# Graph attention with experts on 8 cores: all expert remainders on VectorE, roundings on ScalarE, layer 2 evicted by one VectorE instruction

**Profile.** One profiled execution on the slowest core, in us unless ns is written; L12 is line 12 of the kernel. 1 busy time (PEld: TensorE's weight loads), 2 busy tenths in 40 slices (PEclk: granted clock), 3 DMA queues, 4 the chain that ended last, 5 costly groups with the idle time before them and its releaser, 6 DMA issues.

```text
span 120.4 us, 1827 instructions; the slowest of 8 cores (117.5 to 120.4 us)
## 1 busy us (share of the span) xinstructions
PE 94.0 (78%) x525; PEld 75.4 (63%) x525; DVE 104.3 (87%) x282; ACT 75.4 (63%) x124; POOL 75.0 (62%) x67
## 2 busy tenths in 40 slices
PE   4973856799878797879659995999779499994970
PEld 4863545689667776768639974788347178853630
DVE  0295799999999989999997579799999999999771
ACT  4103455969757996798356493899485747776620
POOL 3646573989895989697499337008675565555500
PEclk9998699999999999999986999999999959997699
DMA  3799999998749000000000000000000000020002
GB/s 95 178 301 301 329 332 331 322 322 286 208 182 320 26 8 0 0 3 0 0 0 0 5 0 0 0 0 0 0 5 0 0 3 0 0 87 3 0 0 87
DMA packets 3194, 11.25 MB, mean 93 GB/s; under 512 B 360, under 2 KB 496, under 8 KB 3056
## 3 DMA queue, kind: packets, MB, share of 16 engines
q1 hardware_dynamic: 3184, 11.13, 28.9%
HBM read 10.61 MB, written 0.52 MB: 92 GB/s over the span
## 4 chain that ended last, share of the span: by engine, by line
DVE 49%; PE 20%; issue 19%; ACT 4%; DMA 4%; DVEq 0%; SPq 0%; ACTq 0%
DVE a_g L717 15%; PE bank L850 5%; DVE score L649 5%; PE bank L878 5%; DVE a_hi L706 5%; DMA x_t<-x_pairs 4%; DVE w_hi L699 3%; DVE n_stats L589 3%; DVE y_out L601 3%; PE bank L853 2%; DVE xn L689 2%; PE bank L927 2%; ACT slope_part L455 2%; DVE x L666 2%; PE bank L924 2%
## 5 line engine op out<-in xcount | busy, mean ns | idle before, releaser
L434 POOL TENSOR_TENSOR a_lo<-a_g,a_hi 128x512 fp32r<-128x512 f32 x14 | 20.7, 1491 | 19.4 <-ACT a_hi L439 19.4
L717 DVE TENSOR_TENSOR a_g<-a,route_b 128x512 f32<-128x512 f32 x16 | 20.3, 1291 | 0.8 <-ACT a L503 0.8
L362 POOL TENSOR_TENSOR n_rstd<-n_var,minus_half 128x8 f32<-128x8 f32 x8 | 13.1, 1639 | 9.8 <-DVE n_var L596 9.8
L878 PE MATMUL bank<-probsT,xs 128*128 128x128 f32 x128 | 16.1, 279 | 3.8 <-ACT probsT L439 3.8
L878 PEld LDWEIGHTS bank<-probsT,xs 128*128 128x128 f32 x128 | 15.0, 192 | 5.1 <-issue 5.0
L439 ACT ACTIVATE a_hi<-a_g 128x512 fp32r<-128x512 f32 x16 | 9.9, 629 | 11.3 <-DVE a_g L717 10.6
L927 PE MATMUL bank<-a_lo,w_hi 128*128 128x512 f32 x32 | 14.2, 445 | 2.2 <-DVE a_lo L709 1.6
L850 PE MATMUL bank<-ident,r_kept 128*128 128x128 f32 x64 | 9.5, 296 | 8.2 <-DVE r_kept L641 5.4
L924 PE MATMUL bank<-a_hi,w_hi 128*128 128x512 f32 x32 | 14.4, 449 | 1.9 <-DVE a_hi L706 1.9
L369 POOL TENSOR_TENSOR xs<-x_t,n_rstd 128x1024 f32<-128x1024 f32 x8 | 15.3, 1916 | 0.0
L464 ACT ACTIVATE probs<-score,neg_max 128x1024 f32<-128x1024 f32 x8 | 9.2, 1148 | 8.8 <-DVE neg_max L654 8.8
(11 more groups left out here) (110 smaller groups left out, 207.2 us busy)
## 6 DMA issues: line engine op xcount, KB each, us to landing
adj_t<-adj SPq DMA_DIRECT2D x8, 512.0 KB, 8.7
x_t<-x_pairs SPq DMA_DIRECT2D x7, 512.0 KB, 8.3
w_raw<-weights SPq DMA_DIRECT2D x1, 1536.0 KB, 17.0
x_t<-x_pairs SPq DMA_DIRECT2D x2, 256.0 KB, 4.8
own<-x_own SPq DMA_DIRECT2D x1, 512.0 KB, 10.7
out_T<-y_out SPq DMA_DIRECT2D x2, 256.0 KB, 2.1
small<-smalls SPq DMA_DIRECT2D x1, 113.0 KB, 2.6
bo_sb<-bo SPq DMA_DIRECT2D x1, 4.0 KB
```

Of the source, the lines that this page charges most:

```text
L434: tt(a2_lo[:, k % 3], a2_g[:, k % G_SLOTS], a2_hi[:, k % 3].bitcast(F32), ALU.subtract).then_inc(lo2_ready["pool"], 1)
L717: v.tensor_tensor(a2_g[:, k % G_SLOTS].rearrange("p (b f) -> p b f", f=P), a2[:, k % A2_SLOTS].rearrange("p (b f) -> p b f", f=P), route_b ...
L878: last = mm(attT_ps, xs[:, b % XS_SLOTS, t], probsT[:, b % 2, t * P:(t + 1) * P], start=(t == 0), stop=(t == T - 1))
```

**Old kernel.**

| | before |
|---|---|
| time, median of 3 | 122.72 us (122.68 to 123.23) |
| span of the profiled execution, slowest core | 120.4 us |
| VectorE (DVE) busy | 104.3 us, 87% |
| TensorE (PE) busy | 94.0 us, 78% |
| ScalarE (ACT) busy | 75.4 us, 63% |
| GpSimd (POOL) busy | 75.0 us, 62% |
| chain that ended last | DVE 49%, PE 20%, issue 19%, ACT 4%, DMA 4% |
| gate product, line 717 | 16, mean 1291 ns |
| second remainder on GpSimd, line 434 | 14, mean 1491 ns |
| first remainder on VectorE, line 709 | 16, mean 881 ns |
| second rounding on ScalarE, line 439 | 16, mean 629 ns |
| granted TensorE clock, windows 95:100, 100:105, 110:115 | 0.66, 1.00, 0.67 |

**Computes.**

```
x  = x + attention(layernorm(x), adj, W, a)        # (8, 1024, 128), masked softmax over 1024 nodes
n  = layernorm(x)
w  = softmax(mean(n, axis=0) @ Wr + br)            # gate: (1024, 8), one row for each node
h  = relu(bn1(n @ W1[e] + b1[e]))                  # for each of 8 experts, all widths 128
h  = relu(bn2(h @ W2[e] + b2[e]))                  # bn(h) = g*(h - m)*rsqrt(v + 1e-3) + b
y  = h @ Wo[e] + bo[e]
out = x + sum over e of w[node, e] * y[e]
```

**Change tried.** The batch norm of layer 2 is rearranged. Its scale s2 is multiplied into W2 on the chip: s2 is spread over partitions with eight transposes, and VectorE forms the product before W2 is split. What is left of layer 2's eviction is max(z, -t2) times the gate, one `scalar_tensor_tensor` of VectorE that reads PSUM; the missing +t2 goes through Wo once for each expert and is added to bo. Units 0 to 5 still get their relu from ScalarE, and the VectorE instruction only adds -t2 there. ScalarE does the first rounding as well as the second; VectorE does both remainders; GpSimd has no work in the expert layers, and makes all remainders of the weights before it sums the tokens. The order of the ticks is new.

```diff
-            tt(bn_s[:, 0:E], bn_t[:, 0:E], minus_half[:, 0:E], ALU.pow).then_inc(bn_step, 1)
+            tt(bn_s[:, E:], bn_t[:, E:], minus_half[:, E:], ALU.pow).then_inc(bn_step, 1)
+            pool.wait_ge(bn_step, 2)
+            tt(bn_s[:, E:], bn_s[:, E:], pair[1][:, E:], ALU.mult).then_inc(s2_ready, 1)
...
-            for i in range(1, 4):
+            for i in range(1, 6):
                 weights_lo(i)
...
-            for i in range(4, 6):
-                weights_lo(i)
-            for k in range(UNITS):
-
-                if lo2_engine(k) == "pool":
...
+            def hi1(k):
+                act.wait_ge(a1_ready, k + 1)
+                if k >= 3:
+                    act.wait_ge(z2_ready, k - 2)
+                copy(a1_hi[:, k % 3], a1[:, k % 2]).then_inc(hi1_ready, 1)
...
-                nc.scalar.activation(a2[:, k % A2_SLOTS], bank[:, 2 + k % 2], ACT.Relu, bias=bn_t[:, E + e:E + e + 1],
-                                     scale=bn_s[:, E + e:E + e + 1]).then_inc(a2_ready, 1)
+                nc.scalar.activation(a2[:, k], bank[:, 2 + k % 2], ACT.Relu, bias=bn_t[:, E + e:E + e + 1]).then_inc(a2_ready, 1)
...
-                v.tensor_copy(a1_hi[:, k % 3], a1[:, k % 2]).then_inc(hi1_ready, 1)
-                between()
-                dve.wait_ge(hi1_ready, k + 1)
                 v.tensor_tensor(a1_lo[:, k % 3], a1[:, k % 2], a1_hi[:, k % 3].bitcast(F32), ALU.subtract).then_inc(lo1_ready, 1)
 
+            def weights_scaled():
+
+                dve.wait_ge(w_loaded, 16)
+                dve.wait_ge(s2_b_ready, 2)
+                v.tensor_tensor(w_raw[:, 1], w_raw[:, 1], s2_b[:], ALU.mult).then_inc(w2_ready, 1)
+
             def gate(k):
+
                 e, _ = unit(k)
-                dve.wait_ge(a2_ready, k + 1)
                 dve.wait_ge(rtb_ready, e // 4 + 1)
+                if k < EARLY:
+                    dve.wait_ge(a2_ready, k + 1)
+                    values, op = a2[:, k], ALU.add
+                else:
+                    dve.wait_ge(z2_ready, k + 1)
+                    values, op = bank[:, 2 + k % 2], ALU.max
                 if k >= G_SLOTS:
-                    await_lo2(dve, k - G_SLOTS)
-                v.tensor_tensor(a2_g[:, k % G_SLOTS].rearrange("p (b f) -> p b f", f=P),
-                                a2[:, k % A2_SLOTS].rearrange("p (b f) -> p b f", f=P),
-                                route_b[:, e:e + 1].to_broadcast([P, HALF // P, P]), ALU.mult).then_inc(gate_ready, 1)
+                    dve.wait_ge(lo2_ready, k - G_SLOTS + 1)
+                v.scalar_tensor_tensor(a2_g[:, k % G_SLOTS].rearrange("p (b f) -> p b f", f=P),
+                                       values.rearrange("p (b f) -> p b f", f=P), neg_t2[:, e:e + 1],
+                                       route_b[:, e:e + 1].to_broadcast([P, HALF // P, P]), op, ALU.mult).then_inc(gate_ready, 1)
...
+            for k in range(UNITS):
+                for n in split1_before(k):
+                    split1(n)
+                gate(k)
+                if k >= 1:
+                    split2(k - 1)
+                if k == E + 3:
                     output(0)
...
+                elif k - 2 < EARLY:
                     pe.wait_ge(a2_ready, k - 1)
                 else:
-                    pe.wait_ge(pT_ready, 2 * B)
+                    pe.wait_ge(gate_ready, k - 1)
...
+            for tick in range(6, UNITS + 3):
                 if tick < UNITS:
                     layer1(tick)
-
-                for k in gated_in(tick - 3)[1:]:
+                for k in third_layer_in(tick):
                     layer3(k)
-                if tick - 2 < UNITS - 1:
-                    layer2(tick - 2)
...
+                if tick <= UNITS:
+                    layer2(tick - 1)
...
+            def third_layer_in(tick):
+
+                return [k for k in range(UNITS) if max(k + 3, 7 + k // 2) == tick]
+
+            def split1_before(k):
+
+                return [n for n in range(6, UNITS) if min(n - 1, 2 * (n - 6) + 1) == k]
+
+            def split_in(tick):
+
+                return [k for k in range(UNITS) if max(k + 2, 6 + k // 2) == tick]
```

More of the change, by code:

```diff
@@ L42, with gat_moe @@
 G_SLOTS = 3
-A2_SLOTS = 10
+EARLY = 6
 DVE_TILES = [8, 8, 4, 4, 4, 4, 4, 4]
 L_DVE = 3
-def gat_moe(nc, x_pairs, x_own, adj, smalls, weights, bo, out):
+def gat_moe(nc, x_pairs, x_own, adj, smalls, weights, out):
     B, _, TP, D, _ = x_pairs.shape
@@ L56, in gat_moe @@
     T = N // P
-    E = bo.shape[0]
+    E = weights.shape[2]
     TOK = B * P
@@ L80, in gat_moe @@
         prm = small[:, D + 2 + 2 * E:D + 2 + 12 * E]
+        bo_T = small[:, D + 2 + 12 * E:D + 2 + 13 * E]
         W_stats = sb("W_stats", [P, 6])
@@ L89, in gat_moe @@
         w_lo = sb("w_lo", [P, 3, E * P], F32R)
+        s2_b = sb("s2_b", [P, E * P])
         bn_s = sb("bn_s", [P, 2 * E])
         bn_t = sb("bn_t", [P, 2 * E])
-        bo_sb = sb("bo_sb", [E, D])
+        neg_t2 = sb("neg_t2", [P, E])
+        shift_T = sb("shift_T", [P, E])
+        shift = sb("shift", [E, D])
         x_t = sb("x_t", [P, X_SLOTS, TP * D * 2])
@@ L145, in gat_moe @@
         a1_lo = sb("a1_lo", [P, 3, HALF], F32R)
-        a2 = sb("a2", [P, A2_SLOTS, HALF])
+        a2 = sb("a2", [P, EARLY, HALF])
         ownT = a2[:, 0:2].rearrange("p a n -> p (a n)").rearrange("p (b n) -> p b n", n=P)
@@ L161, in gat_moe @@
         routeT_ps = bank[0:E, 5, 2 * P:3 * P]
+        shift_T_ps, shift_ps = bank[:, 5, 3 * P:3 * P + E], bank[0:E, 4, 0:P]
         yc_ps = bank[:, 5, 3 * P:4 * P]
@@ L169, in gat_moe @@
         w_loaded = sem("w_loaded")
-        bo_loaded = sem("bo_loaded")
         stored = sem("stored")
@@ L183, in gat_moe @@
         w_lo_ready = sem("w_lo_ready")
+        s2_ready = sem("s2_ready")
+        s2_psum = sem("s2_psum")
+        s2_b_ready = sem("s2_b_ready")
+        w2_ready = sem("w2_ready")
+        shift_T_psum = sem("shift_T_psum")
+        shift_T_ready = sem("shift_T_ready")
+        shift_psum = sem("shift_psum")
+        shift_ready = sem("shift_ready")
         ownT_psum = sem("ownT_psum")
@@ L241, in gat_moe @@
         hi2_ready = sem("hi2_ready")
-        lo2_ready = dict(pool=sem("lo2_ready_pool"), dve=sem("lo2_ready_dve"))
+        lo2_ready = sem("lo2_ready")
         y_psum = sem("y_psum")
@@ L322, in _ @@
             sp.dma_start(w_raw[:].rearrange("p w n -> p (w n)"), weights.rearrange("p w e n -> p (w e n)")).then_inc(w_loaded, 16)
-            sp.dma_start(bo_sb[:], bo).then_inc(bo_loaded, 16)
             load_adj(3)
@@ L380, in weights_lo @@
                 pool.wait_ge(w_hi_ready, i + 1)
-                tt(w_lo[:, i, half(part)], w_raw[:, i, half(part)], w_hi[:, i, half(part)].bitcast(F32), ALU.subtract).then_inc(w_lo_ready, 1)
+                tt(w_lo[:, i, half(part)], w_raw[:, i, half(part)], w_hi[:, i, half(part)].bitcast(F32),
+                   ALU.subtract).then_inc(w_lo_ready, 1)
             pool.wait_ge(ident_ready, 1)
@@ L394, in _ @@
             weighted(1)
-            tt(bn_s[:, E:], bn_t[:, E:], minus_half[:, E:], ALU.pow).then_inc(bn_step, 1)
+            tt(bn_s[:, 0:E], bn_t[:, 0:E], minus_half[:, 0:E], ALU.pow).then_inc(bn_step, 1)
             rstd(1)
@@ L408, in _ @@
                     pool.wait_ge(bn_step, 3)
-                    tt(bn_s[:], bn_s[:], pair[1], ALU.mult).then_inc(bn_step, 1)
+                    tt(bn_s[:, 0:E], bn_s[:, 0:E], pair[1][:, 0:E], ALU.mult).then_inc(bn_step, 1)
                     tt(bn_t[:], pair[2], pair[3], ALU.subtract).then_inc(bn_step, 1)
                     pool.wait_ge(bn_step, 5)
+                    pool.wait_ge(s2_ready, 1)
                     tt(bn_t[:], bn_t[:], bn_s[:], ALU.mult).then_inc(bn_step, 1)
@@ L414, in _ @@
                     tt(bn_t[:], bn_t[:], pair[4], ALU.add).then_inc(bn_step, 1)
+                    pool.wait_ge(bn_step, 7)
+                    nc.gpsimd.tensor_scalar(neg_t2[:], bn_t[:, E:], -1.0, 1.0, ALU.mult, ALU.mult).then_inc(bn_step, 1)
             weights_lo(0)
             rstd2(2)
-            for i in range(1, 4):
+            for i in range(1, 6):
                 weights_lo(i)
@@ L500, in relu2 @@
                 act.wait_ge(z2_ready, k + 1)
-                if k >= A2_SLOTS:
-                    act.wait_ge(gate_ready, k - A2_SLOTS + 1)
-                nc.scalar.activation(a2[:, k % A2_SLOTS], bank[:, 2 + k % 2], ACT.Relu, bias=bn_t[:, E + e:E + e + 1],
-                                     scale=bn_s[:, E + e:E + e + 1]).then_inc(a2_ready, 1)
+                nc.scalar.activation(a2[:, k], bank[:, 2 + k % 2], ACT.Relu, bias=bn_t[:, E + e:E + e + 1]).then_inc(a2_ready, 1)
             def hi2(k):
@@ L510, in hi2, with copy_s2 @@
                 copy(a2_hi[:, k % 3], a2_g[:, k % G_SLOTS]).then_inc(hi2_ready, 1)
+            def copy_s2(h):
+                act.wait_ge(s2_psum, h + 1)
+                copy(s2_b[:, half(h)], bank[:, 6 + h]).then_inc(s2_b_ready, 1)
             act.wait_ge(wr_psum, 1)
@@ L531, in _ @@
                 else:
```

(116 more changed lines are left out.)

**Effect.** The edit cost 0.63% of the run time.

| | before | after |
|---|---|---|
| time, median of 20 | 122.37 us | 123.13 us |
| ratio after / before | | 1.0063, 95% interval 1.0038 to 1.0088 |
| span of the profiled execution | 120.4 us (core 6) | 120.5 us (core 3) |
| DVE busy / PE busy / ACT busy / POOL busy | 104.3 / 94.0 / 75.4 / 75.0 us | 94.9 / 97.0 / 78.7 / 56.0 us |
| first gate's start to last addition's start, mean of 8 cores | 37.7 us | 36.1 us |

The forecast was 115.0 us; the kernel became slightly slower. VectorE did lose work. The view by windows has, after the stretch and its length, busy us and count of each engine in the order PE, PEld (TensorE's weight loads), DVE, ACT, POOL, then the granted clock. The first line is the changed kernel on core 3, from the first gate to the last addition; the second is the kernel before on core 6.

The account below looks back on a forecast made before the run. VectorE sets the expert stage's pace before; after, evenly loaded VectorE, TensorE and ScalarE plus waits and last unit give about 30 us, 8 less. With plus 0.5 ahead: 122.7 - 8 + 0.5 = about 115.2; predicted 115.0 us, range 112.0 to 118.5.

Parts of the forecast that it names:

- forecast to fall from 38.3 to 30 us: First gate's start to last addition's end: about 30 us instead of 38.3, 8 us less.
- 43 instructions ahead of the last addition: VectorE, expert stage: 16 gates, 10 first remainders, 16 second remainders, one addition, at about 0.61 us each: 26 us.
- The stretching beside GpSimd: VectorE, expert stage: instructions stretch while GpSimd runs, a gate to 1.78 us; the change takes GpSimd out.
- The 0.65 us given for a gate with GpSimd idle: VectorE, kernel before: a gate took 0.65 us with GpSimd idle, 1.78 us beside its remainders.
- The 2 us allowed for stretches of TensorE at half clock: TensorE, expert stage: 37 products of three matmuls, 26 us at full clock, perhaps 28 with half-clock stretches.
- 2 us for the engines waiting for each other: Expert stage: three engines so evenly loaded wait for each other; 2 us added.
- three sums of work (26, 28 and 22 us): Expert stage loads: VectorE 26 us, TensorE perhaps 28 us with half-clock stretches, ScalarE some 22 us.
- 2 us for the last unit's way out: End of the expert stage: last gate, rounding, remainder, matmul and addition in a row; 2 us added.
- its sentence on a slower outcome: Expert stage: tick order chains the engines, 2.6 us per unit, 41 us for 16, kernel about 125 us; slower 0.03.
- plus 0.5 us net: Ahead of the first gate: W2's scaling and more ScalarE roundings, less casts and stretched normalisation; net plus 0.5 us.
- 1.5 us for scaling W2: Ahead of the expert stage: a 128x1024 product enters the chain of weight roundings; plus 1.5 us.
- 1 us that comes back: Ahead of the expert stage: four VectorE casts and the stretched normalisation come back, about 1 us.

**Why the prediction was wrong.**

The prediction said 115.0 us; measured were 123.13 us against 122.37 us before, 0.6% slower (ratio 1.0063, interval 1.0038 to 1.0088).

**The main cause.** The expert stage, from the start of the first gate product to the end of the last addition, was forecast to fall from 38.3 to 30 us; it fell only to 36.8 us. (Without the 0.69 us of the addition itself, as the stage is given from here on, it fell from 37.7 to 36.1 us.) About half of the 6.8 us that were missed, 3.3 us, is shown to come from one thing: the new order of the work ties the engines into a ring: TensorE's layer 2 and layer 1 stand in its queue behind a layer 3 that waits for a remainder, which VectorE makes only after the next gate, which waits for layer 2. One turn is 2.70 us a unit, while TensorE's nine matmuls need 2.1 us and VectorE's three instructions 2.0 us. With layer 2 put ahead of layer 3 in TensorE's queue, and no work changed, the stage took 32.8 us and the kernel 119.81 us (ratio 0.9755, interval 0.9551 to 0.9959). With the second remainder put ahead of the gate on VectorE, and TensorE's order left alone, the stage took 34.6 us. With both orders changed it took 33.6 us and not less than 32.8, because VectorE's order adds a way of its own: gate, ScalarE's rounding, remainder, next gate, 2.05 us. The Trainium skill (TensorE: Matmul & The Clock Gate, section The mechanism) says of matmuls "strict FIFO, no reordering"; by that rule a matmul that waits holds all behind it, and the trace agrees: the third matmul of layer 3 waits 0.36 us for the remainder, and layer 2 starts 0.34 us after it although its operands were ready.

**What held.** The count of VectorE's work was right, and its length nearly so. 43 instructions ahead of the last addition at 0.61 us from start to start were to be 26 us; they kept VectorE busy for 28.1 us (28.8 with the addition, where it had been 36.5). The gate as `scalar_tensor_tensor` took 0.75 us, with 0.66 us to the next start, so 16 of them add 0.8 us; and the pitch of 0.61 us holds only where instructions follow each other directly: the 14 after which VectorE had to wait count with their full length, which adds about 1.1 us. The stretching beside GpSimd disappeared as said: the gate took 0.75 us where it had taken up to 1.78 us. (The 0.65 us given for a gate with GpSimd idle is half of a row of two gates that overlap; one took 0.69 us.) The 2 us allowed for stretches of TensorE at half clock were not needed: the granted clock was 1.00 in the stage on all eight cores.

**The step that failed.** The prediction added 2 us for the engines waiting for each other, after comparing three sums of work (26, 28 and 22 us), and 2 us for the last unit's way out. Beside the 0.69 us of the addition itself that leaves 3.3 us of waiting; VectorE was idle for 8.1 us of the 36.1 us. From the ninth gate on, these waits were no surcharge on the larger sum: they were set by the longest way round through the queues divided by the units it covers, and the sum that gave 115 us left that out. The prediction came near it in its sentence on a slower outcome, with 2.6 us for each unit, 125 us and a chance of 3%. That figure is close to the 2.70 us measured partly by luck: the chain it named ran from layer 2 to a gate two units back, a remainder three back and ScalarE, and not through TensorE's queue, where layer 2 stands behind layer 3; and with ScalarE's part of it taken away the 2.70 us stayed. Nor did it hold for all 16 units: the earlier ticks do two gated units in 3.38 us, hence 123 and not 125 us.

**ScalarE's rounding was not the cause of the 2.70 us.** By the groups, VectorE's first remainder waited 7.3 us for ScalarE's rounding of layer 1, 5.5 us of them in the expert stage. With that rounding back on VectorE from unit 6 on, the gates were still 2.70 us apart and the stage took 36.6 us. The releaser that a row names is the last link; the ring was as long without it.

**Ahead of the stage.** The prediction had plus 0.5 us net: 1.5 us for scaling W2 less 1 us that comes back. Measured from the first rounding of the weights to the first gate, it was plus 1.1 us (25.95 instead of 24.9 us, means of 8 cores). With the product cut to one column it took 24.8 us, so the product cost 1.2 us, all on the path. The stretched normalisation did shrink, from 2.52 to 0.60 us, but between it and the first gate VectorE now waited 2.7 us for ScalarE instead of 0.5 us; by the trace the roundings added to ScalarE are part of that.

**What stays open.** The two stretches give minus 0.5 us; the time rose by 0.8 us. The first weight rounding began 0.7 us later in the mean of the 8 cores (53.9 instead of 53.25 us), but it differs by 2.4 and 2.7 us between the cores of these two executions, and in the six other runs, which have the changed kernel's work up to there, its mean lay between 52.6 and 54.3 us: chance is enough to account for it. Also, the stage stayed at 32.8 us with the better order of TensorE, 33.5 us with the last addition: 3.5 us above the forecast. VectorE did 27.8 us of work there, 1.8 more than counted, and the rest is waiting, 4.3 us of it first remainders that wait for ScalarE. One such wait is plain in the changed kernel's trace:

```profile
81.17 0.75 DVE L734 SCALAR_TENSOR_TENSOR a_g<-a,neg_t,route_b 128x512 f32<-128x512 f32 x1 [0.37 <-ACT route_b L428]
83.00 0.69 DVE L714 TENSOR_TENSOR a_lo<-a,a_hi 128x512 fp32r<-128x512 f32 x1 [1.07 <-ACT a_hi L428]
83.61 0.75 DVE L734 SCALAR_TENSOR_TENSOR a_g<-a,neg_t,route_b 128x512 f32<-128x512 f32 x1
```

The second gate starts 2.44 us after the first because it stands behind that remainder. Taking the rounding off ScalarE did not shorten the stage: with TensorE's order mended and the rounding of units 6 to 15 back on VectorE it took 33.3 us, as VectorE then had 3.6 us more to do. Whether another order of the first units would shorten it was not tried.

**What to carry to other kernels.**

When work moves between engines, add up not only each engine's sum but the ways round: follow one result through the in-order queues until it comes back to the same instruction a unit or two later, and divide by the units passed. Put last in a queue what waits longest: an instruction with a late operand (here the third matmul of layer 3) in front of one that is ready hands its wait on to everything behind it. The name behind a wait tells who came last, not whose removal would help; an order changed without changing the work is the clean test of that.

**What the runs showed of the hardware that was not expected.**

- The stage's length hardly varied from core to core, 36.11 to 36.17 us, where the stretch ahead of it varied by over 1 us; it is by far the finer measure for a change that acts there.
- The gate as `scalar_tensor_tensor` took 0.75 us for 128x512 whether its first operand lay in SBUF or in PSUM; `tensor_tensor` of that size took 0.69 us with GpSimd idle.
- With TensorE's order mended, a granted clock of 0.87 and 0.79 in two neighbouring windows went with a stage 1.3 us longer (34.15 instead of 32.8 us). In the kernel before, the stage did not follow the clock: it took 37.6 to 37.9 us on the six cores with a mean granted clock of 0.91 in it, and 37.7 us on the two with 0.96. There VectorE, and not TensorE, was busy nearly all the time.
